# A transformer layer on eight cores: products of ones on TensorE before the first tile, and a new order of the second group's squares, norms and last tile

## The chip, the cores and the metric

The kernel runs on the 8 cores of one Trainium2 chip. Each core works through one element of the batch, and the cores exchange nothing. The time is the device time of one launch in microseconds (us), set by the slowest core. The profile is that of core 6, which was the slowest in the profiled execution.

## The reference

One layer in the pre-norm form on x of 8 x 2048 x 2048 float32. Of it, the start is what the change touches:

```python
h = _layernorm(x)                                   # (2048 tokens x 2048)
q = rmsnorm(h @ q_a_w, q_a_ln_w) @ q_b_w            # 2048 -> 1536 -> 16 heads x 192
kv_raw = h @ kv_a_w                                 # 2048 -> 512 + 16 x 64
kv_latent = rmsnorm(kv_raw[..., :512], kv_a_ln_w)
k_rope = kv_raw[..., 512:]
kv = kv_latent @ kv_b_w                             # k_nope and v of 16 heads
# causal attention with scores (q . k) * scale, softmax, @ o_w, added to x
# then a second layernorm and a mixture of 32 rank-16 experts, top 2, added to x
```

## The kernel before

Each engine has its program written out by hand, and semaphores order them. The arrays in SBUF are named AB (bfloat16 columns) and AF (float32 columns), the eight PSUM banks are PS. Tokens are cut into 16 tiles of 128 (index c) and 4 groups of 512 (index g); tile c belongs to group c // 4.

**Phase 1** is where the change lies. For each tile x is loaded (`load_xa`, 1 MB), VectorE computes mean and variance (`dve_stats`, L891 to L897), ScalarE computes the reciprocal root with Ln and Exp (`act_ln`, L1223 and L1226), and the tile is normalised to h: by ScalarE for tiles 0 to 2 (`act_norm`, L1250), by VectorE for the others (`dve_norm`, L907). TensorE turns h in two halves of eight transposes (`pe_tr`, L622) and ScalarE or VectorE copies each half to the operand HT (`act_tr`, L1238; the copies of L956). Tiles 12 to 15 are turned by DMA. Semaphore t_ev counts the copied halves. Tile 3 is the first one that VectorE normalises.

Then TensorE runs, for each group g, twelve blocks b = 0 to 11 (`pe_first`, L639). A block is 16 matmuls of 128 weights by 512 tokens that add up in one bank, and five banks (NBA) turn round. Block b of group 0 waits for its weights (w_in of block b), and block 0 of each group for all eight halves of the group (t_ev at 8(g+1)). ScalarE empties the bank (`act_first`): blocks 0 to 3 are the kv latent (L1264), 4 to 11 the rope part of k (L1269), which SyncE stores to memory (L375). VectorE adds up the squares of blocks 0 to 3 (`dve_kv_square`, L915 to L923). After block 5 TensorE sums them with one matmul of ones (L575), which waits for them (ks_rdy); ScalarE makes the reciprocal root (`act_kv_root`), and VectorE scales the latent (`dve_kv_latent`, L929).

While group g runs, the four tiles of group g+1 are prepared. Three tables say after which block: TR_AT after which block TensorE turns each tile and ScalarE copies it, LN_AT after which block ScalarE computes each root, both read as "after act_first of block b". In ScalarE's loop the order at one b is act_first, act_kv_root (b = 5), act_ln, act_tr. VectorE's order is written in `vector_program`. pe_tr of a tile past 3 waits until the copy of the same half of the tile before is done, since they share banks 6 and 7. X_BEHIND lists the weight blocks behind whose load GpSimd puts the loads of x tiles 4 to 7.

The loads go through two queues. GpSimd's (q0) takes weight blocks 0 to 13, tiles 4 to 7 and then the weights of head 0, in order. SyncE's (q1) takes tiles 0 to 3, and later tiles 8 to 11: 8 and 9 are issued after weight block 11 is in (w_in11, L368), 10 and 11 two stores further on, each after h of the tile four before it.

After group 3 comes phase 2 (q's latent, 48 blocks of L639), then the projections of head 0: four `kn` (L819), four `qr` of 12 matmuls (L830), `nk`, four `qn` and so on. For `nk` (L835) TensorE multiplies squares of k by ones: it waits for six squares (L1177), which VectorE computes in `dve_k_squares` after each `qr` part: one each for parts 0 and 1, two each for parts 2 and 3 (those of the rope part wait for kr_in0). Then follow the heads of attention and the output phase, which the change leaves alone.

Of the kernel before, what the change touches and what calls it, by code (L numbers as in the profile page):

```python
# [29 lines left out]
O_ONES = 256  # L30
# [9 lines left out]
O_W = 76416  # L40
# [58 lines left out]
NBA = 5  # L99

(S_MEAN, S_VAR, S_VARR, S_T0, S_RSTD, S_MEAN1, S_VAR1, S_VARR1, S_T01, S_RSTD1, S_NEGM1, S_ZR,
 S_S2G, S_DEN, S_REC, S_GA, S_F0, S_F1, S_F2) = range(19)
X_BEHIND = (5, 6, 7, 9)
TR_AT = ((6, 7, 9, 10), (4, 6, 8, 10), (), ())
LN_AT = ((4, 6, 8, 9), (0, 2, 4, 6), (0, 2, 4, 6), ())

SEMS = ("const", "ident", "set_rdy", "eps", "ha_mb", "ha_rdy", "small", "awb_pe", "aw_act", "x_in0", "x_in1", "x_in2", "x_in3",
        "xs_in0", "xs_in1", "xs_in2", "xs_in3",
        "w_in0", "w_in1", "w_in2", "w_in3", "w_in4", "w_in5", "w_in6", "w_in7", "w_in8", "w_in9",
        "w_in10", "w_in11", "w_in12", "w_in13", "ln_var", "ln_log", "ln_rstd", "h_rdy", "t_pe",  # L110
# [148 lines left out]
def build():  # L259
# [25 lines left out]
    with contextlib.ExitStack() as es:  # L285
# [5 lines left out]
        def B(off, w, p0=0, p1=128):  # L291
            return AB[p0:p1, off:off + w]
# [4 lines left out]
        def PB(b, o=0, w=512, p0=0, p1=128):  # L297
            return PS[p0:p1, 512 * b + o: 512 * b + o + w]
# [263 lines left out]


        def tensor_program(e):
            e.wait_ge(S["ident"], 16)
            for c in range(4):
                pe_tr(e, c)
            for g in range(4):
                for b in range(12):
                    pe_first(e, 12 * g + b, g, b)  # L570
                    if b == 5:
                        e.wait_ge(S["ks_rdy"], g + 1)
                        if g >= 1:
                            e.wait_ge(S["rk_log"], g)
                        e.matmul(PB(5), B(O_ONES, 128), B(P1_ACCB, 512), start=True, stop=True,  # L575
                                 skip_group_check=True).then_inc(S["ks_pe"], 1)
                    if b in TR_AT[g]:
                        pe_tr(e, 4 * g + 4 + TR_AT[g].index(b))
            e.wait_ge(S["small"], 32)
            e.matmul(PB(7, 0, NE), B(O_WAB, 128, 0, NE), B(O_ATTRB, NE, 0, NE),  # L580
                     start=True, stop=True, skip_group_check=True).then_inc(S["awb_pe"], 1)
            for b in range(12):
                for g in range(4):
                    pe_first(e, 48 + 4 * b + g, g, 12 + b)
            e.wait_ge(S["aw_act"], 1)

            for num, (kind, whose, part, size, _) in enumerate(GROUPS[0]):
                pe_proj(e, num, kind, whose, part, 0, size, size)
                if num == 3:
                    for g in range(4):  # L590
                        e.wait_ge(S["acc"], 41 + g)
                        e.matmul(PB(2 + g), B(O_ONES, 128), B(P2_ACCB + 512 * g, 512), start=True,
                                 stop=True, skip_group_check=True).then_inc(S["qs_pe"], 1)
            pe_scores(e, 0)
            for h in range(NH):
                for n in range(NS):
                    st = NS * h + n
                    if st + 1 < NS * NH:
                        pe_scores(e, st + 1)
                    for piece in FILL[h][n]:  # L600
                        pe_proj(e, *piece)
                    if h == NH - 1:
                        for g, k in O_FILL[n]:
                            pe_first_out(e, g, k)
                    if st >= 1:
                        pe_pv(e, st - 1)
            for g, k in O_FILL[NS]:
                pe_first_out(e, g, k)
            pe_pv(e, NS * NH - 1)

            for i in range(1, NTC - 1):
                pe_out_step(e, i)
            pe_out_end(e)

        def pe_tr(e, c):

            wait_h(e, c)
            for half in range(2):
                if c >= 4:
                    e.wait_ge(S["t_ev"], 2 * (c - 1) + half + 1)  # L620
                for k in range(8):
                    m = e.transpose(PBH(tr_bank(c, half), 128 * k, 128),  # L622
                                    B(HB(c) + 1024 * half + 128 * k, 128), B(O_ID, 128))
                m.then_inc(S["t_pe"], 1)

        def pe_first(e, n, g, w):

            if n >= NBA:
                e.wait_ge(S["a_ev"], n - NBA + 1)
            if g == 0:  # L630
                e.wait_ge(S[f"w_in{w_slot(w)}"], 16 * w_round(w))
            if w == 0 and g < 3:
                e.wait_ge(S["t_ev"], 8 * (g + 1))
            elif w == 0:
                e.wait_ge(S["ht_in0"], 32)
                e.wait_ge(S["ht_in1"], 32)
            s = O_W + 2048 * w_slot(w)
            for k in range(16):
                m = e.matmul(PB(n % NBA), B(s + 128 * k, 128), B(HT(g, k), 512),  # L639
                             start=(k == 0), stop=(k == 15), skip_group_check=True)  # L640
            m.then_inc(S["a_pe"], 1)

        def pe_out_step(e, i):

# [239 lines left out]
        def dve_stats(e, c):  # L884
            p = ln_at(c)
            if c // 4 == 1:
                e.wait_ge(S[f"xs_in{c % 4}"], 16)
            else:
                e.wait_ge(S[f"x_in{c % 4}"], 16 * max(c // 4, 1))
            for q in range(4):  # L890
                e.bn_stats(F(F_BN + 24 * (c % 2) + 6 * q, 6), XA(c)[:, 512 * q:512 * q + 512])  # L891
            e.drain()
            e.bn_aggr(F(F_ST + S_MEAN + p, 2), F(F_BN + 24 * (c % 2), 24))
            e.drain()
            if c < 3:
                e.tensor_scalar_mul(ST(S_MEAN + p), ST(S_MEAN + p), -1.0)
            e.tensor_scalar(ST(S_VARR + p), ST(S_VAR + p), 1e-5, None, ALU.add).then_inc(  # L897
                S["ln_var"], 1)
# [43 lines left out]

        def vector_program(e):
            e.memset(F(F_EPS, 1), 1e-6).then_inc(S["eps"], 1)
            e.memset(B(O_ONES, 128), 1.0)
            e.memset(B(O_OH, 64), 0.0)
            e.drain()
            e.memset(B(O_OH, 32, 0, 64), 1.0)
# [1 line left out]
            for c in range(4):  # L950
                dve_stats(e, c)
            dve_norm(e, 3)
            for c in (2, 3):
                for half in range(2):
                    e.wait_ge(S["t_pe"], 2 * c + half + 1)
                    e.tensor_copy(tr_to(c, half), PBH(tr_bank(c, half)).rearrange(  # L956
                        "p (f t) -> p f t", t=128)).then_inc(S["t_ev"], 1)
            e.wait_ge(S["const"], 48)
            for g in range(4):
                c = 4 * g + 4  # L960
                warm = g < 3
                for b in range(4):
                    if b in (0, 2) and g in (1, 2):
                        dve_stats(e, c + b // 2)
                        dve_norm(e, c + b // 2)
                    dve_kv_square(e, g, b)
                if g == 0:
                    for d in (c, c + 1):
                        dve_stats(e, d)
                        dve_norm(e, d)  # L970
                    dve_kv_latent(e, g)
                if warm:
                    dve_stats(e, c + 2)
                    dve_norm(e, c + 2)
                if g > 0:
                    dve_kv_latent(e, g)
                if warm:
                    dve_stats(e, c + 3)
                    dve_norm(e, c + 3)
# [12 lines left out]
            for num, (kind, whose, part, _, _) in enumerate(GROUPS[0]):  # L992
                dve_proj(e, num, kind, whose, part)
                if num == 0:
                    dve_q_sum(e, 47)
                if kind == "qr":
                    dve_k_squares(e, whose, part)
            dve_bias(e, 0)
            for h in range(NH):
                for n in range(NS):  # L1000
# [230 lines left out]
            return B(HT(g, 8 * half), 4096).rearrange("p (f t) -> p f t", t=512)[  # L1231
                :, :, 128 * i:128 * i + 128]

        def act_tr(e, c):

            for half in range(2):
                e.wait_ge(S["t_pe"], 2 * c + half + 1)
                e.activation(tr_to(c, half), PBH(tr_bank(c, half)).rearrange("p (f t) -> p f t", t=128),  # L1238
                             ACT.Copy).then_inc(S["t_ev"], 1)
# [41 lines left out]
        def scalar_program(e):  # L1281
            e.wait_ge(S["eps"], 1)
            act_load_roots(e)
            for c in range(3):
                act_ln(e, c)
                act_norm(e, c)
            act_ln(e, 3)
            act_tr(e, 0)
            act_tr(e, 1)
            for g in range(4):  # L1290
                c = 4 * g + 4
                for b in range(12):
                    act_first(e, g, b)
                    if b == 5:
                        act_kv_root(e, g)
                    if b in LN_AT[g]:
                        act_ln(e, c + LN_AT[g].index(b))
                    if b in TR_AT[g]:
                        act_tr(e, c + TR_AT[g].index(b))
# [154 lines left out]
```

## Time and profile before

| | us |
|---|---|
| runs (3) | 1477.41 median, 1476.61 to 1477.57 |
| the profiled execution | 1478.17 |
| its span on core 6, first to last instruction | 1476.6 |
| spans of the 8 cores | 1471.7 to 1476.6 |
| TensorE busy | 1439.4 (97%) |
| VectorE, ScalarE, GpSimd busy | 700.6, 518.4, 168.7 |

The whole span is TensorE's, but for its first 27 us, a few waits up to 114 us, one near 393 us and the last 17 us. A time in a row is counted from the span's start. A matmul's duration in a row holds its way through the array; how fast they follow one another is read from the length of a merged piece and its count.

### The profile page before, as it was taken

The numbers are of one execution on the slowest core, as the hardware profiler recorded it, in microseconds if no ns is written. First come the engines' busy times: TensorE is split into PE (matmuls) and PEld (weight loads), VectorE is DVE, ScalarE is ACT, GpSimd is POOL, SyncE is SP. The second block draws the span as 40 slices with busy tenths as digits, with TensorE's granted clock in tenths as the row PEclk, the third lists the DMA queues.
The fourth block names the chain that finished last, engine by engine and source line by source line (L and its number), as shares of the span: only waits on it lengthen the run. The fifth ranks groups of instructions, "written<-read, shape, count | busy, mean of one in ns | idle before, by whom it ended". The sixth has DMA issues, their size and how long they took to land.

```text
span 1476.6 us, 28342 instructions; the slowest of 8 cores (1471.7 to 1476.6 us)
## 1 busy us (share of the span) xinstructions
PE 1439.4 (97%) x9697; PEld 762.7 (52%) x9697; DVE 700.6 (47%) x1442; ACT 518.4 (35%) x916; POOL 168.7 (11%) x358
## 2 busy tenths in 40 slices
PE   4999999999999999999999999999999999999998
PEld 2444444444355655556656565565655444444443
DVE  4655313433454444454444544445442555556555
ACT  3423221111145555555555555555566000000001
POOL 3000000000211111211112111221122000000000
PEclk9999999999999999999999999999999999999999
DMA  9965551000773202232022220322269776667523
GB/s 209 225 178 150 112 106 30 1 0 1 129 133 51 37 16 44 37 51 37 12 48 37 48 37 12 51 37 37 37 136 173 139 178 147 153 147 175 139 79 100
DMA packets 141095, 128.13 MB, mean 87 GB/s; under 512 B 117920, under 2 KB 122144, under 8 KB 135072
## 3 DMA queue, kind: packets, MB, share of 16 engines
q1 hardware_dynamic: 127472, 83.19, 22.9%
q0 software_dynamic: 13488, 43.14, 18.3%
q8 instruction: 85, 1.39, 0.4%
q14 instruction: 50, 0.41, 0.1%
HBM read 115.70 MB, written 29.36 MB: 98 GB/s over the span
## 4 chain that ended last, share of the span: by engine, by line
PE 89%; DMA 5%; DVE 2%; issue 1%; DVEq 1%; SPq 1%; ACT 1%; POOL 0%; ACTq 0%; POOLq 0%
PE PS L639 18%; PE PS L830 17%; PE PS L767 13%; PE PS L876 9%; PE PS L852 8%; PE PS L854 8%; PE PS L824 4%; PE PS L706 4%; PE PS L819 4%; PE PS L797 3%; DMA AB<-wab 3%; DMA AB<-x 1%; PE PS L835 1%; PE PS L753 1%; DVE AF L891 1%
## 5 line engine op out<-in xcount | busy, mean ns | idle before, releaser
L1327 ACT ACTIVATE AB<-PS,AF 128x512 bf16<-128x512 f32 (+3 forms) x640 | 396.7, 623 | 328.1 <-PE PS L854 311.3
L639 PE MATMUL PS<-AB 128*128 128x512 bf16 x1536 | 336.3, 381 | 1.6 <-DVE AB L956 0.9
L830 PE MATMUL PS<-AB 128*128 128x512 bf16 x1152 | 312.9, 381 | 0.0
L639 PEld LDWEIGHTS PS<-AB 128*128 128x128 bf16 x1536 | 150.3, 98 | 182.6 <-issue 5.3
L876 PEld LDWEIGHTS PS<-AB 128*128 128x128 bf16 x2176 | 167.0, 98 | 127.3 <-issue 18.1
L876 PE MATMUL PS<-AB 128*128 128x129 bf16 x2176 | 228.2, 220 | 0.0
L852 PE MATMUL PS<-AB 128*128 128x512 bf16 (+3 forms) x640 | 222.0, 347 | 0.7 <-ACT AB L1327 0.5
L854 PE MATMUL PS<-AB 128*128 128x512 bf16 (+3 forms) x640 | 222.1, 347 | 0.0
L767 PE MATMUL PS<-AB 128*128 128x512 bf16 x960 | 216.0, 379 | 0.0
L1150 DVE TENSOR_TENSOR AB<-PS,AB 128x512 bf16<-128x512 f32 x96 | 66.4, 692 | 256.6 <-PE PS L830 256.6
L533 POOL TENSOR_TENSOR AB<-AB 128x128 bf16<-128x128 bf16 x256 | 114.2, 451 | 579.0 <-ACT AB L1327 578.4
L830 PEld LDWEIGHTS PS<-AB 128*128 128x128 bf16 x1152 | 111.1, 98 | 118.7 <-issue 8.4
L767 PEld LDWEIGHTS PS<-AB 128*128 128x128 bf16 x960 | 92.8, 98 | 111.6
L1177 DVE TENSOR_TENSOR AB<-AB 128x512 bf16<-128x512 bf16 x224 | 99.4, 478 | 13.0 <-PE PS L835 1.7
L988 DVE TENSOR_SCALAR AB<-PS,AF 128x512 bf16<-128x512 f32 x48 | 36.1, 751 | 119.4 <-PE PS L639 119.4
L1380 ACT ACTIVATE AF<-PS,AF 128x32 f32<-128x32 f32 x16 | 4.6, 288 | 204.1 <-DVE AF L1051 204.1
L1310 ACT ACTIVATE AB<-PS 128x512 f32<-128x512 f32 x48 | 28.7, 597 | 135.2 <-DVE AB L988 135.2
L824 PE MATMUL PS<-AB 128*128 128x128 bf16 x1024 | 75.2, 219 | 0.3 <-DVE AB L1150 0.2
L824 PEld LDWEIGHTS PS<-AB 128*128 128x128 bf16 x1024 | 65.6, 98 | 18.2 <-issue 0.9
L819 PE MATMUL PS<-AB 128*128 128x512 bf16 x256 | 70.9, 379 | 1.6 <-DVE AB L1145 1.4
L852 PEld LDWEIGHTS PS<-AB 128*128 128x128 bf16 x640 | 62.6, 98 | 7.7 <-issue 1.3
L1034 DVE SCALAR_TENSOR_TENSOR AB<-PS,AF,AB 128x512 f32<-128x512 f32 x64 | 47.4, 747 | 38.2 <-PE PS L797 37.9
(107 smaller groups left out, 1047.1 us busy)
## 6 DMA issues: line engine op xcount, KB each, us to landing
AB<-x SPq DMA_DIRECT2D x28, 1024.0 KB, 8.4
out<-AB SPq DMA_DIRECT2D x14, 1024.0 KB, 6.1
AB<-wab POOLq DMA_DIRECT2D x24, 512.0 KB, 12.8
AB<-ow POOLq DMA_DIRECT2D x16, 512.0 KB, 22.8
attn_spill<-AB SPq DMA_DIRECT2D x64, 128.0 KB, 2.1
AB<-qbn POOLq DMA_DIRECT2D x16, 384.0 KB, 9.0
AB<-x POOLq DMA_DIRECT2D x4, 1024.0 KB, 29.8
AB<-kvb POOLq DMA_DIRECT2D x16, 256.0 KB, 7.5
```

The lines of the kernel that those rows point to most:

```text
L533: e.tensor_tensor(dg, dg, B(O_KEEP, 128), ALU.mult).then_inc(S["mask_rdy"], 1)
L639: m = e.matmul(PB(n % NBA), B(s + 128 * k, 128), B(HT(g, k), 512), start=(k == 0), stop=(k == 15), skip_group_check=True)
L767: m = e.matmul(PB(n % 3), B(at_base(i) + 128 * k, 128), B(ow_at(k) + 512 * g, 512), start=(k == 0), stop=(k == 15), skip_group_check=True)
L819: m = e.matmul(PB(bank), B(A_W[b] + 128 * k, 128), B(O_KVLAT + 2048 * part + 512 * k, 512), start=(k == 0), stop=(k == size - 1), skip_gro ...
L824: m = e.matmul(PB(bank, 128 * t, 128), B(O_KVLAT + 2048 * part + 512 * kk + 128 * t, 128), B(A_W[b] + 512 + 128 * kk, 128), start=(k == 0) ...
L830: m = e.matmul(PB(bank), B(w + 128 * k, 128), QLAT(part, k), start=(k == 0), stop=(k == size - 1), skip_group_check=True)
L852: e.matmul(PB(st % 2, o, w), B(A_KN[b] + 128 * j, 128), B(A_QN[b] + q0, w), start=True, stop=False, skip_group_check=True)
L854: e.matmul(PB(st % 2, o, w), B(A_KR[b] + 128 * j, 128), B(A_QR[(h // 2) % 2] + q0, w), start=False, stop=True, skip_group_check=True).then ...
L876: m = e.matmul(PB(2 + 2 * (gen % 2) + i // 2, 129 * (i % 2), 129), B(p + 128 * i, 128), B(A_V + 2112 * (h % 2) + 132 * j, 129), start=(j = ...
L1150: e.tensor_tensor(dst, PB(bank), RSTQ(part), ALU.mult).then_inc(S["pj_ev"], 1)
L1177: e.tensor_tensor(B(A_SQ + o, w), B(of, w), B(of, w), ALU.mult).then_inc(S["sq_rdy"], 1)
L1327: e.activation(B(A_P + 512 * (st % NP) + o, w), PB(st % 2, o, w), ACT.Exp, bias=F(F_NB + h % 2, 1), scale=SCALE).then_inc(S["exp_act"], 1)
```

## The change

TensorE gets 150 products of ones by ones (128 x 128 each) as soon as VectorE has written the ones, and 60, 24, 12 and 12 more behind the transposes of tiles 0 to 3. They write to bank 7 (the last twelve to bank 0) and nothing reads them. ScalarE copies tile 0's transposes right after it normalised tile 0, and one half of tile 2; VectorE copies three halves in place of four. Tile 7's load goes behind weight block 11 in place of 9, and its turn from behind block 10 of group 0 into group 1: the first three blocks of group 1 run on tokens 0 to 383, with the turn of tile 7 after the second of them, and then on tokens 384 to 511. In group 1 VectorE does all four squares ahead of tile 9's statistics and norm, and scales the latent ahead of tile 10's norm in place of behind it. Last, the squares of k for head 0 are each done one `qr` part earlier.

```diff
-X_BEHIND = (5, 6, 7, 9)
-TR_AT = ((6, 7, 9, 10), (4, 6, 8, 10), (), ())
-LN_AT = ((4, 6, 8, 9), (0, 2, 4, 6), (0, 2, 4, 6), ())
+X_BEHIND = (5, 6, 7, 11)
+TR_AT = ((6, 7, 9, 11), (4, 6, 8, 10), (), ())
+LN_AT = ((4, 6, 8, 11), (2, 5, 7, 8), (0, 2, 4, 6), ())
...
         def tensor_program(e):
+            e.wait_ge(S["ones"], 1)
+            pe_warm(e, 150, 7)
             e.wait_ge(S["ident"], 16)
             for c in range(4):
                 pe_tr(e, c)
+                pe_warm(e, (60, 24, 12, 12)[c], 7 if c < 3 else 0)
             for g in range(4):
                 for b in range(12):
-                    pe_first(e, 12 * g + b, g, b)
+                    if g == 1 and b == 0:
+                        for d in range(3):
+                            pe_first_part(e, 12 + d, 1, d, 0, 384)
+                            if d == 1:
+                                pe_tr(e, 7)
+                        for d in range(3):
+                            pe_first_part(e, 12 + d, 1, d, 384, 512)
+                    if g != 1 or b > 2:
+                        pe_first(e, 12 * g + b, g, b)
...
+        def pe_warm(e, count, bank):
+
+            for _ in range(count):
+                e.matmul(PB(bank, 0, 128), B(O_ONES, 128), B(O_ONES, 128), start=True, stop=True,
+                         skip_group_check=True)
+
...
+        def pe_first_part(e, n, g, w, t0, t1):
+
+            if t0 == 0:
+                e.wait_ge(S["a_ev"], n - NBA + 1)
+            if w == 0 and t0 == 0:
+                e.wait_ge(S["t_ev"], 8 * g + 6)
+            if w == 0 and t0 > 0:
+                e.wait_ge(S["t_ev"], 8 * g + 8)
+            s = O_W + 2048 * w_slot(w)
+            for k in range(16):
+                m = e.matmul(PB(n % NBA, t0, t1 - t0), B(s + 128 * k, 128),
+                             B(HT(g, k) + t0, t1 - t0), start=(k == 0 and t0 == 0),
+                             stop=(k == 15 and t1 == 512), skip_group_check=True)
+            if t1 == 512:
+                m.then_inc(S["a_pe"], 1)
...
-            for c in (2, 3):
-                for half in range(2):
+            for c, half in ((2, 0), (3, 0), (3, 1)):
...
                 for b in range(4):
-                    if b in (0, 2) and g in (1, 2):
+                    if b == 0 and g in (1, 2) or b == 2 and g == 2:
                         dve_stats(e, c + b // 2)
                         dve_norm(e, c + b // 2)
                     dve_kv_square(e, g, b)
                 if g == 0:
-                    for d in (c, c + 1):
-                        dve_stats(e, d)
-                        dve_norm(e, d)
+                    dve_stats(e, c)
+                    dve_norm(e, c)
+                if g < 2:
+                    dve_stats(e, c + 1)
+                    dve_norm(e, c + 1)
+                if g == 0:
                     dve_kv_latent(e, g)
                 if warm:
                     dve_stats(e, c + 2)
+                    if g == 1:
+                        dve_kv_latent(e, g)
                     dve_norm(e, c + 2)
-                if g > 0:
+                if g >= 2:
                     dve_kv_latent(e, g)
...
                 if kind == "qr":
-                    dve_k_squares(e, whose, part)
+                    for p in ((0, 1), (2,), (3,), ())[part]:
+                        dve_k_squares(e, whose, p)
...
             for c in range(3):
                 act_ln(e, c)
                 act_norm(e, c)
+                if c == 0:
+                    act_tr(e, 0)
             act_ln(e, 3)
-            act_tr(e, 0)
             act_tr(e, 1)
+            act_tr(e, 2, (1,))
```

## Rows read from the trace of the kernel before

**Rows 1.** The page's first line: span and cores.
```profile
span 1476.6 us, 28342 instructions; the slowest of 8 cores (1471.7 to 1476.6 us)
```

**Rows 2.** Waits, 20 to 130 us: waiting line <- releaser: us in total, times, longest.
```profile
PE PS L622 <- ACT AB L1238: 2.7, 4, 1.6
PE PS L575 <- DVE AB L923: 1.6, 1, 1.6
PE PS L639 <- DMA AB<-wab: 0.6, 1, 0.6
```

**Rows 3.** Timeline, 0 to 60 us: start, us, engine, line, operation, count [idle before].
```profile
11.78 2.09 ACT L1250 ACTIVATE AB<-AB,AF 128x2048 bf16<-128x2048 f32 x1
14.02 1.86 PE L622 MATMUL PS<-AB 128*128 128x128 bf16 x16 [14.02 <-ACT AB L1250]
...
22.96 3.75 ACT L1238 ACTIVATE AB<-PS 128x1024 bf16<-128x1024 bf16 x4
23.23 1.35 DVE L907 TENSOR_SCALAR AB<-AB,AF 128x2048 bf16<-128x2048 f32 x1 [0.77 <-ACT AF L1226]
24.49 2.05 DVE L956 COPY AB<-PS 128x1024 bf16<-128x1024 bf16 x3
...
27.52 23.39 PE L639 MATMUL PS<-AB 128*128 128x512 bf16 x96 [0.94 <-DVE AB L956]
```

**Rows 4.** Windows: span, PE, PEld, DVE, ACT, POOL busy, granted clock, DMA share, GB/s.
```profile
27.50:32.60 5.10, 5.08 (x13) 1.75 (x14) 0.00 (x0) 0.00 (x0) 2.90 (x6) 1.00 1.03 168
32.60:50.70 18.10, 18.10 (x85) 8.24 (x84) 8.28 (x14) 3.39 (x7) 0.00 (x0) 1.00 1.02 252
...
394.00:398.00 4.00, 4.00 (x15) 1.50 (x12) 0.69 (x1) 0.00 (x0) 0.00 (x0) 0.57 1.06 159
```

**Rows 5.** Timeline of TensorE, 0 to 130 us.
```profile
54.42 1.06 PE L622 MATMUL PS<-AB 128*128 128x128 bf16 x16
...
59.66 7.07 PE L639 MATMUL PS<-AB 128*128 128x512 bf16 x32
...
68.25 3.61 PE L639 MATMUL PS<-AB 128*128 128x512 bf16 x16 [0.63 <-DMA AB<-wab]
...
72.60 20.88 PE L639 MATMUL PS<-AB 128*128 128x512 bf16 x96
...
122.90 7.29 PE L639 MATMUL PS<-AB 128*128 128x512 bf16 x33
```

**Rows 6.** DMA issues from 22.8 to 23.0 us: count, KB, us to landing.
```profile
AB<-wab POOLq DMA_DIRECT2D x1, 512.0 KB, 35.3
```

**Rows 7.** DMA issues from 25.1 to 25.3 us.
```profile
AB<-x POOLq DMA_DIRECT2D x1, 1024.0 KB, 39.5
```

**Rows 8.** The chain that ended last, 0 to 260 us: start, us, what.
```profile
26.17 45.43 DMA AB<-wab
...
71.73 11.93 DMA AB<-x
```

**Rows 9.** Timeline of all engines, 59 to 125 us.
```profile
83.76 2.47 DVE L891 BATCH_NORM_STATS2 AF<-AB 128x6 f32<-128x512 f32 x4 [12.76 <-DMA AB<-x]
...
87.56 1.35 DVE L907 TENSOR_SCALAR AB<-AB,AF 128x2048 bf16<-128x2048 f32 x1 [0.77 <-ACT AF L1226]
```

**Rows 10.** Groups by form, 400 to 600 us: the narrower matmul of attention.
```profile
L852 PE MATMUL PS<-AB 128*128 128x384 bf16 x17 | 5.5, 326 | 0.0
```

**Rows 11.** Timeline, 370 to 410 us: around the product of k's squares.
```profile
391.75 0.69 DVE L1150 TENSOR_TENSOR AB<-PS,AB 128x512 bf16<-128x512 f32 x1 [0.96 <-PE PS L830]
...
393.52 0.61 PE L835 MATMUL PS<-AB 128*32 128x512 bf16 x8 [1.95 <-DVE AB L1177]
...
394.07 12.22 PE L830 MATMUL PS<-AB 128*128 128x512 bf16 x48
```

**Rows 12.** Waits of TensorE on core 5, whole span.
```profile
PE PS L639 <- DMA AB<-wab: 2.5, 2, 2.2
```

**Rows 13.** Windows of core 1, 380 to 400 us.
```profile
380.00:400.00 20.00, 18.05 (x90) 7.97 (x89) 8.90 (x18) 4.73 (x8) 7.39 (x14) 1.00 1.03 156
```

More of the change, by code:

```diff
@@ L102 @@
  S_S2G, S_DEN, S_REC, S_GA, S_F0, S_F1, S_F2) = range(19)
-X_BEHIND = (5, 6, 7, 9)
-TR_AT = ((6, 7, 9, 10), (4, 6, 8, 10), (), ())
-LN_AT = ((4, 6, 8, 9), (0, 2, 4, 6), (0, 2, 4, 6), ())
-SEMS = ("const", "ident", "set_rdy", "eps", "ha_mb", "ha_rdy", "small", "awb_pe", "aw_act", "x_in0", "x_in1", "x_in2", "x_in3",
+X_BEHIND = (5, 6, 7, 11)
+TR_AT = ((6, 7, 9, 11), (4, 6, 8, 10), (), ())
+LN_AT = ((4, 6, 8, 11), (2, 5, 7, 8), (0, 2, 4, 6), ())
+SEMS = ("const", "ident", "ones", "set_rdy", "eps", "ha_mb", "ha_rdy", "small", "awb_pe", "aw_act", "x_in0", "x_in1", "x_in2", "x_in3",
         "xs_in0", "xs_in1", "xs_in2", "xs_in3",
@@ L576, in tensor_program @@
                                  skip_group_check=True).then_inc(S["ks_pe"], 1)
-                    if b in TR_AT[g]:
+                    if b in TR_AT[g] and b < 11:
                         pe_tr(e, 4 * g + 4 + TR_AT[g].index(b))
@@ L944, in vector_program @@
             e.memset(F(F_EPS, 1), 1e-6).then_inc(S["eps"], 1)
-            e.memset(B(O_ONES, 128), 1.0)
+            e.memset(B(O_ONES, 128), 1.0).then_inc(S["ones"], 1)
             e.memset(B(O_OH, 64), 0.0)
@@ L1232, in tr_to, with act_tr @@
                 :, :, 128 * i:128 * i + 128]
-        def act_tr(e, c):
-            for half in range(2):
+        def act_tr(e, c, halves=(0, 1)):
+            for half in halves:
                 e.wait_ge(S["t_pe"], 2 * c + half + 1)
```

## The prediction, made before the result was known

> **What bounds the kernel now.** I first read the spans: all cores end within 5 us of one another, and the slowest, core 6, is the one shown [rows 1]. Its profiled execution took 1478.17 us, 1.57 more than its span and 0.76 more than the median of 1477.41. Then I read what TensorE waits for in the stretch that the change touches [rows 2]: everything after 130 us but one place near 393 us is matmul after matmul, so a microsecond taken out of TensorE's queue early stays out, unless a load is then late. Third, the timeline of the start [rows 3]: tile 0 is normalised by 13.87, its transposes run at 14.02, and the first block starts at 27.52, once tile 3 (normalised by VectorE from 23.23 to 24.58) is turned and copied. Fourth, the pace. In the first 5.10 us of block 0 twelve matmuls of 512 tokens pass, one per 427 ns; from 32.6 us 84 pass in 18.10 us, one per 216 ns [rows 4]. The windows give the granted clock as 1.00 for both, but the one pace is 512 columns at 1.2 GHz and the other that at 2.4 GHz. Transposes tell the same: sixteen take 1.86 us at 14.02 and 1.06 us at 54.42 [rows 3, 5]. Last I read the loads: the first use of block 10 waits 0.63 us for its weights [rows 2, 5], so the loads are just behind TensorE's pace, and a faster TensorE will meet them.
>
> **Part 1, the start.** The 150 products begin at about 1.4 us. At the slow pace (107 ns each) for some 5 us, as in block 0, and then at 56 ns (15 steps of 56 and a last one of 219 ns make the 1.06 us), they end at 1.4 + 5 + 103 x 0.056 = 12.2, ahead of tile 0 at 13.87. So they delay nothing, and transposes take 1.06 in place of 1.86 us. ScalarE now copies tile 0 (3.75 / 4 = 0.94 us a half [rows 3]) ahead of tile 1's root: copies 14.65 to 16.5, tile 1's norm ends 1.1 later than before (19.65), tile 2's at 22.8, tile 3's root about 23.4 and its norm on VectorE 23.5 to 24.9, which is 0.3 later. The products behind the transposes (60 x 0.056 = 3.4, 24: 1.3, 12: 0.7 us) fit in the gaps between tiles, so TensorE turns tile 3 from 24.95 to 25.85. VectorE has three copies of 0.69 in place of four, one behind the other and each half turned by then: 24.9 + 3 x 0.69 = 27.0. Blocks start at 27.05, 0.47 earlier; the twelve last products end at 26.5, just inside. If the clock stays up, the twelve slow matmuls save 12 x 0.211 = 2.53 us more. Together 3.0 us.
>
> **Part 2, what the loads leave of it.** Before, blocks 0 to 7 with two turns and the matmul of ones took 59.66 - 27.52 = 32.14 us. Less 2.53 they take 29.6, so TensorE wants block 8 at 56.7. Its weights land at 22.86 + 35.3 = 58.2 [rows 6] (issued up to 1 us later now, but a queue with 35 us in it doesn't feel that). So TensorE waits 1.5 us, and of the 3.0 only 1.4 are left (58.25 against 59.66). This cover also makes the clock cheap: if all twelve stay slow, block 8 starts at 59.2, which costs 1.0 us and not 2.5.
>
> Block 10 no longer has tile 7 ahead of it. That tile landed at 25.13 + 39.5 = 64.6 and weight block 11 at 26.17 + 45.43 = 71.6 [rows 7, 8]; one slot of the queue is 3.5 us. New: block 10 lands about 64.7 (wanted 66.0), block 11 about 68.15 (wanted 69.45), tile 7 about 71.6 to 71.9. Blocks 8 to 11 with one turn: 58.25 + 4 x 3.453 + 0.89 = 72.95. The three blocks in two pieces: 384 tokens take 326 - 379 + 216 = 163 ns each [rows 10], 16 x 163 = 2.6 us a block, and 128 tokens 16 x 56 = 0.9 us. That is 3.5 us a block for 3.45, +0.15 in all. From tile 8's landing to the end of its norm 83.76 to 88.91 pass, 5.15 us [rows 9], so tile 7 is ready at 77.1; TensorE asks at 72.95 + 5.2 = 78.1. It is covered by 1.0 us. The copies by ScalarE end at 80.6, the pieces of 128 start at 81.6. Block 3 of group 1 starts at 84.3; before, at 72.60 + 4 x 3.453 = 86.4 [rows 5]. **Gain so far 2.1 us.**
>
> SyncE's loads of tiles 8 and 9 hang on block 11 and so start 3.5 us earlier. Tile 8 landed 11.93 us after that [rows 8]: now 80.1. Tile 11's load waits for tile 7's norm (77.1, before 74.7) and holds two k stores behind it, which nobody needs before 99 us; tile 11 itself is needed at about 107, and landed before at 97.
>
> **Part 3, the rest of group 1.** Before, it ran from 86.4 to 122.90 + 3.45 = 126.35, 39.95 us, though nine blocks, four turns and the matmul of ones are 31.1 + 3.6 + 0.2 = 34.9. The rest are the waits of 1.57 (squares), 2.7 (copies between halves) [rows 2] and the broken rhythm of three turns. New, step by step: tile 8's root waits for block 2 (84.9), norm 85.65 to 87.0; squares 87.0 to 92.1; TensorE asks for them at 95.55, so the 1.57 goes. Tile 9's root sits behind block 5 and the kv root (97.7), its norm ends 99.7, TensorE asks at 99.2: this order brings back 0.55 us. Tile 10: root behind block 7, norm ends 106.9, asked at 107.55. Tile 11: statistics to 109.95, norm to 112.0, asked at 115.35. Copies are each done before the next turn. Group 2 starts at 119.75: 35.4 us for 39.95. **Gain 4.55.** What comes after is tied to TensorE's own progress (x loads of tiles 12 to 15, weights of phase 2), and moves with it; nothing waits there in the trace.
>
> **Part 4, the squares of k.** The last `qr` product ends at 391.57. TensorE waits 1.95 us for two squares, runs `nk` at 393.52 and `qn` at 394.07 [rows 11]. After that the granted clock is 0.57 for 4 us [rows 4]: nine matmuls at 427 ns, 1.9 us lost. With the squares one part earlier all six are done at about 390.8. `nk` starts at once; `qn` waits until VectorE emptied the last `qr` bank, 391.75 + 0.69: it starts at 392.5, 1.57 earlier. With so short a wait I expect no slow matmuls. **Gain 3.45**, on cores whose clock fell, as core 6's; core 1 had the same wait, kept 1.00 [rows 13] and gains 1.57.
>
> **Sum.** 2.1 + 4.55 + 3.45 = 10.1 us for core 6: span 1466.5, median of runs 1477.4 - 10.1 = 1467.3. The other cores don't set another end: those whose weights land later (core 5 waits 2.5 us [rows 12]) start group 2 about 1.2 us later than core 6 but come from spans that are shorter by 0.7 to 5.
>
> **Rivals.** *B, the products don't carry the clock to block 0.* Between the transposes TensorE now idles 1.2, 0.9 and 0.5 us. For it: sixteen transposes and a short run of products each time. Against it: waits of up to 1.6 us [rows 2] around 100 us left the pace at 216 ns. Price, by the cover of part 2: 1.0 us, 1468.3. This is where the Trainium skill speaks against the change: "TensorE: Matmul & The Clock Gate", section "HAM oscillation", tells of a kernel whose short runs of matmuls between waits for data each start at the slow clock; by it the price is that of B.
>
> *C, tile 7 shares the engines with tiles 8 to 10.* It used to be in the queue alone; now SyncE issues 2 to 3 MB as its slot begins. With equal shares it takes 2 x 3.45 and lands at 75.0, is ready at 80.2, and TensorE waits 2.1 us with nothing to do behind the turn: 1469.4. For it: the loads are the limit up to 90 us. Against: tile 8 itself took 11.93 us for 1 MB, well over the 6.9 of an equal share, so GpSimd's queue gets more than half. "DMA: Bandwidth & Descriptors" in the Trainium skill, section "Queues, rings and completion order", says that a DMA engine takes turns between the queues that it has work for; by it C would be the case.
>
> *D, group 1's waits move on.* The roots stand two blocks later in ScalarE's order, each with about 0.6 us to spare. If every norm is late by a piece, 1 to 3 of the 4.55 us come back: 1469.3.
>
> *E, slower.* The clock stays down through all products and transposes. Then 150 products last to 17.5, each later set (60 x 0.107 = 6.4 us and so on) is on the path, and blocks start at 36.5, 9 us later than now. Group 1's fourth block starts 8.3 later than before, parts 3 and 4 give back 8.0: 1477.7. From one more block at the slow pace (3.4 us) on it is slower: 1481. Against it: twelve matmuls raised the clock in block 0.
>
> *F, the wait at the squares goes and the clock falls all the same.* Before it TensorE also waits 0.6 us for a bank at 378, and core 1 shows that the fall doesn't follow from the 1.95 us alone. Then 1.9 us stay: 1469.2.
>
> **How the numbers follow.** Forecast as summed 0.56, B 0.13, C 0.12, D 0.09, F 0.07, E 0.03. The last 17 us run on each core at a clock that differs by about 1 us, and the start by up to 1 us (spans of 1471.7 to 1476.6), which I add on both sides; two rivals together reach 1471.5, and no waits at all at tile 9 with earlier weights 1464. So 1464.0 to 1471.5. About 0.2% (3 us) is what a measurement of this kernel can tell from no change: faster means under 1474.5. All cases but E are: faster 0.95, same 0.03, slower 0.02.
>
> **What would show it.** Part 1: transposes of tiles 1 to 3 at 1.06 us, block 0 at 216 ns per matmul from about 27.05. Part 2: a wait of about 1.5 us for the weights ahead of block 8, none ahead of block 10, none ahead of tile 7's turn. Part 3: no wait at L575, one of about 0.5 at tile 9's turn, group 2 at about 119.8. Part 4: no wait of L835, a granted clock of 1.00 from 380 to 400. The prediction is wrong if tile 7 lands after 73, if tile 8 lands after 86, or if blocks start later than before.

## The result, and the profile after

The changed kernel takes 1472.1 us in the median of five runs (1470.86 to 1477.9), the one before 1477.57. The ratio is 0.9971, with a 95% interval of 0.9959 to 0.9983: 4.3 us faster (2.5 to 6.1), where 10.1 was forecast, with a range of 1464.0 to 1471.5. (The medians lie 5.5 us apart; the one run of 1477.9 weighs in the ratio.) Run again on the chip of the experiments it took 1471.26 against 1477.11, ratio 0.9960 (0.9947 to 0.9973), 5.9 us. In some executions the cores of one die show a lower granted clock and take some per cent longer; every median, ratio and mean of cores here leaves these out.

Page of the changed kernel, its first line; it answers to [rows 1]:

```profile
span 1476.4 us, 28956 instructions; the slowest of 8 cores (1465.3 to 1476.4 us)
```

This execution took 1477.9 us, the longest of the five; the other four lie between 1470.86 and 1472.43. Spans of four of its cores, with the mean granted clock:

```profile
core 3: 1466.0 us, clock 0.997
...
core 5: 1469.7 us, clock 0.997
core 6: 1465.3 us, clock 1.000
core 7: 1476.4 us, clock 0.997
```

Core 6, whose rows the prediction used, went from 1476.6 to 1465.3, 11.3 us shorter (forecast 10.1). Not all of this is the change's, as is read below. What sets the time is the slowest of eight, and that is another core now. First core 6, TensorE's timeline, 0 to 130 us (line numbers shifted: L629 are the products of ones, L639 the turns, L656 a whole block, [rows 5] answer):

```profile
1.51 11.07 PE L629 MATMUL PS<-AB 128*128 128x128 bf16 x150 [1.51 <-DVE AB L978]
...
26.98 20.88 PE L656 MATMUL PS<-AB 128*128 128x512 bf16 x96 [0.42 <-DVE AB L988]
...
58.38 7.08 PE L656 MATMUL PS<-AB 128*128 128x512 bf16 x32 [1.61 <-DMA AB<-wab]
...
84.47 7.07 PE L656 MATMUL PS<-AB 128*128 128x512 bf16 x32
...
100.10 1.05 PE L639 MATMUL PS<-AB 128*128 128x128 bf16 x16 [0.55 <-DVE AB L940]
...
116.59 11.60 PE L656 MATMUL PS<-AB 128*128 128x512 bf16 x53
```

The products end at 12.6, ahead of tile 0's turn. Block 0 starts at 26.98 at the fast pace (96 matmuls in 20.88 us; before, 23.39 [rows 3]). Block 8 waits 1.61 us for its weights, block 3 of group 1 starts at 84.47, the turn of tile 9 waits 0.55 us, and group 2 starts at 116.59 + 3.45 = 120.0. The prediction had 27.05, 1.5, 84.3, 0.55 and 119.75.

Same core, timeline around the squares of k, as [rows 11] (L868 is `nk`, L863 the `qn` behind it):

```profile
385.19 0.61 PE L868 MATMUL PS<-AB 128*32 128x512 bf16 x8
...
386.38 10.52 PE L863 MATMUL PS<-AB 128*128 128x512 bf16 x48 [0.57 <-DVE AB L1188]
```

No wait for squares, one of 0.57 us for the bank, and 48 matmuls in 10.52 us where they took 12.22. By their end core 6 is 406.29 - 396.90 = 9.4 us ahead of the kernel before. Far behind, the same sixteen turns of the output phase, first before, then after:

```profile
1454.13 1.06 PE L693 MATMUL PS<-AB 128*128 128x128 bf16 x16
```

```profile
1444.47 1.06 PE L726 MATMUL PS<-AB 128*128 128x128 bf16 x16
```

From there to the end it took 22.5 us before and takes 20.8 now, so 1.6 of the 11.3 us come from a stretch in which the change does nothing. Now core 5 of the same execution, TensorE's timeline and below it the windows around it:

```profile
59.37 9.84 PE L656 MATMUL PS<-AB 128*128 128x512 bf16 x32 [3.25 <-DMA AB<-wab]
```

```profile
55.00:60.00 5.00, 1.75 (x20) 1.17 (x18) 3.92 (x8) 2.43 (x3) 0.00 (x0) 0.82 1.09 202
60.00:65.00 5.00, 5.00 (x13) 1.80 (x12) 0.00 (x0) 0.00 (x0) 0.00 (x0) 0.50 1.04 172
```

Block 8's weights come at 59.4, TensorE has waited 3.25 us for them, and the granted clock is then 0.50, the 1.2 GHz level: 32 matmuls take 9.84 us in place of 7.07. This core's last block of group 1 starts at 120.34, 3.75 us behind core 6: 0.99 us is the later start of block 8, nearly all the rest the slow matmuls. Last, core 7, all engines and TensorE around 1150 us:

```profile
1116.41 30.30 SPq L476 DMA_TRANSPOSE AB<-attn_spill  x2
...
1152.51 0.58 PE L739 MATMUL PS<-AB 128*128 128x512 bf16 x1 [5.07 <-DMA AB<-AB]
```

Two DMA transposes kept SyncE's queue for 30.3 us (22.4 on core 6), the next one was late, TensorE waited 5.07 us, and its matmuls started slow. From `nk` to its end core 7 took 1089.0 us, the other seven 1080.1 to 1081.8, so this cost about 8 us. It is code that the change leaves alone; none of the other nine runs of the changed kernel took more than 1472.75 us.

### The profile page after: what moved, and what is told of

The parts are those of the page before. It is cut to its first block, busy times and chain, and to the rows that moved or that the text cites. A ratio compares the mean times of both kernels' runs of the same rounds, so it can differ in the third digit from the quotient of the medians.

```text
span 1476.4 us, 28956 instructions; the slowest of 8 cores (1465.3 to 1476.4 us)
## 1 busy us (share of the span) xinstructions
PE 1451.6 (98%) x10003; PEld 778.7 (53%) x10003; DVE 699.6 (47%) x1441; ACT 519.5 (35%) x917; POOL 168.6 (11%) x358
## 4 chain that ended last, share of the span: by engine, by line
PE 91%; DMA 4%; SPq 3%; DVE 1%; issue 1%; ACT 1%; DVEq 0%; POOL 0%; ACTq 0%; POOLq 0%
PE PS L656 20%; PE PS L863 17%; PE PS L800 13%; PE PS L909 8%; PE PS L885 8%; PE PS L887 8%; PE PS L739 4%; PE PS L857 4%; PE PS L852 4%; PE PS L830 3%; SPq L476 2%; DMA AB<-wab 2%; PE PS L868 1%; DMA AB<-x 1%; PE PS L670 1%
## 5 line engine op out<-in xcount | busy, mean ns | idle before, releaser
L656 PE MATMUL PS<-AB 128*128 128x512 bf16 x1488 | 323.6, 379 | 3.8 <-DMA AB<-wab 3.4
L863 PE MATMUL PS<-AB 128*128 128x512 bf16 x1152 | 311.2, 379 | 0.6 <-DVE AB L1188 0.6
L656 PEld LDWEIGHTS PS<-AB 128*128 128x128 bf16 x1488 | 145.0, 98 | 177.6 <-issue 4.8
L800 PE MATMUL PS<-AB 128*128 128x512 bf16 x960 | 216.0, 379 | 0.0
L863 PEld LDWEIGHTS PS<-AB 128*128 128x128 bf16 x1152 | 110.7, 98 | 118.0 <-issue 6.6
L852 PE MATMUL PS<-AB 128*128 128x512 bf16 x256 | 71.1, 379 | 1.6 <-DVE AB L1183 1.4
L739 PE MATMUL PS<-AB 128*128 128x512 bf16 x256 | 66.3, 386 | 5.1 <-DMA AB<-AB 5.1
## 6 DMA issues: line engine op xcount, KB each, us to landing
AB<-ow POOLq DMA_DIRECT2D x16, 512.0 KB, 25.1
```

Source lines behind the costliest of these rows:

```text
L739: e.matmul(PB(u), B(h2t + 128 * k, 128), B(P_UA + 512 * k, 512), start=(k == 0), stop=(k == 15), skip_group_check=True)
L800: m = e.matmul(PB(n % 3), B(at_base(i) + 128 * k, 128), B(ow_at(k) + 512 * g, 512), start=(k == 0), stop=(k == 15), skip_group_check=True)
L852: m = e.matmul(PB(bank), B(A_W[b] + 128 * k, 128), B(O_KVLAT + 2048 * part + 512 * k, 512), start=(k == 0), stop=(k == size - 1), skip_gro ...
L863: m = e.matmul(PB(bank), B(w + 128 * k, 128), QLAT(part, k), start=(k == 0), stop=(k == size - 1), skip_group_check=True)
```

## The experiments

Two theories. **L**: the loads set the start. Block 8 waits for its weights, and where it waits about 3 us the clock falls behind it and costs about 2.8 us more on that core, which then is the slowest, so that what the products bring is given back on the core that counts. **P**: the products bring their 2.5 us, and what is missing was lost to disturbances like that of core 7.

Each figure is a median, with the ratio to runs of the kernel before on the same chip (1476.52, 1477.11 and 1477.91 us in the three sets). As the slowest core is a matter of chance, I also give "mean of cores": the mean span of the eight cores over the timed runs, against that of the kernel before in the same set. For the kernel before it was 1473.6, 1473.7 and 1474.35 in the three sets.

**e1, the changed kernel without products.**

```diff
-            pe_warm(e, 150, 7)
...
-                pe_warm(e, (60, 24, 12, 12)[c], 7 if c < 3 else 0)
```

> The changed kernel without the 258 products of ones, all else as it is. Theory L (the loads set the start: block 8 waits for its weights, and where it waits about 3 us the clock falls after it and 2.8 us more are lost on that core, which then is the slowest): transposes of tiles 0 to 3 and the first 12 matmuls go back to the slow pace, block 0 still starts within 1 us, block 8 starts at about 59.7 on most cores (1.4 later than with products) with a wait of 0 to 1 us, and no core falls to the slow clock after it; the slowest core hardly changes, so the time is within 1.5 us of the changed kernel's 1472.1. Theory P (the products bring their full 2.5 us, and the missing microseconds come from disturbances in the output phase that have nothing to do with the start): 2.5 us slower than the changed kernel, 1474.5 or more.

Measured: 1469.97 us, ratio 0.9965 (0.9952 to 0.9977), mean of cores -6.2 us. No difference from the kernel with products is clear of the noise (e5: 0.9960, -5.8). TensorE's timeline of core 5, then core 3 and core 0:

```profile
27.16 22.56 PE L653 MATMUL PS<-AB 128*128 128x512 bf16 x96 [0.94 <-DVE AB L985]
```

```profile
28.15 20.88 PE L653 MATMUL PS<-AB 128*128 128x512 bf16 x96 [0.94 <-DVE AB L985]
```

```profile
59.12 3.40 PE L653 MATMUL PS<-AB 128*128 128x512 bf16 x15 [1.32 <-DMA AB<-wab]
```

Block 0 is slow again on five cores (22.56 us for 20.88 on core 5), but on cores 0, 3 and 6 it runs fast without any product; why there is open. The wait at block 8 is gone on six cores and at most 1.32 us on the other two; no core's clock falls behind it. L's forecast came, the 2.5 us of P didn't.

**e2, the wait covered.**

```diff
+                    if g == 0 and b == 8:
+                        e.wait_ge(S["a_ev"], 4)
+                        pe_warm(e, 24, 3)
```

> The changed kernel with 24 more products of ones (1.4 us) right ahead of block 8, where TensorE waits for weights. Theory L: the products fill the wait, so that nothing is later on a core with a wait of 1.4 us and the idle stretch of the late cores shrinks from 3.3 to 1.9 us; no core has a granted clock under 1.00 between 58 and 70 us, the mean span stays and the slowest core is 1 to 2.5 us faster: 1470 to 1471. Theory P: no change beyond 0.5 us either way.

Measured: 1469.81 us, ratio 0.9953 (0.9940 to 0.9966), mean of cores -6.85. Core 1, TensorE's timeline:

```profile
27.45 20.88 PE L659 MATMUL PS<-AB 128*128 128x512 bf16 x96 [0.42 <-DVE AB L991]
...
59.30 7.07 PE L659 MATMUL PS<-AB 128*128 128x512 bf16 x32 [0.72 <-DMA AB<-wab]
```

What is left of the wait behind the cover is 0.72 us at most, and no core's clock falls at block 8. As the cover itself takes time, this says that no weights were very late here, so a late load was not put to the test; 1.0 us of gain on e5 is inside the intervals.

**e3, the products alone on the kernel before.** The last twelve, behind tile 3, are left out, and ScalarE copies in its old order.

```diff
+            e.wait_ge(S["ones"], 1)
+            pe_warm(e, 150, 7)
...
+                pe_warm(e, (60, 24, 12, 0)[c], 7)
```

> The kernel before with the products (150, 60, 24 and 12 of them) and nothing else. Theory L: block 0 runs at the fast pace and block 8 waits 1 to 3 us for its weights, block 10 waits again, and starts at the 68.2 us that its weights allow: time within 0.7 us of before. Theory P: 2.5 to 3.3 us faster than before.

Measured: 1477.75 us, ratio 1.0006 (0.9997 to 1.0015), mean of cores +0.7. TensorE's timeline of core 3, then core 5, then core 4:

```profile
26.19 20.88 PE L648 MATMUL PS<-AB 128*128 128x512 bf16 x96 [1.34 <-DVE AB L965]
...
59.13 7.07 PE L648 MATMUL PS<-AB 128*128 128x512 bf16 x32 [3.15 <-DMA AB<-wab]
...
68.59 3.61 PE L648 MATMUL PS<-AB 128*128 128x512 bf16 x16 [1.49 <-DMA AB<-wab]
```

```profile
69.77 5.30 PE L648 MATMUL PS<-AB 128*128 128x512 bf16 x16 [3.43 <-DMA AB<-wab]
```

```profile
28.12 22.25 PE L648 MATMUL PS<-AB 128*128 128x512 bf16 x96 [1.34 <-DVE AB L965]
```

On five cores, core 3 among them, block 0 is fast, and what it gains is waited for at blocks 8 and 10; on cores 1, 2, 5 and 7 the clock falls behind one of these waits (core 5: 5.30 us for a block of 3.61). On cores 0, 4 and 5 block 0 is slow all or part of the way in spite of the products, behind a wait of 1.34 to 1.72 us. So this run speaks against P, but not all its cores had the gain that was to be tested.

**e4, the squares of k alone.**

```diff
-                    dve_k_squares(e, whose, part)
+                    for p in ((0, 1), (2,), (3,), ())[part]:
+                        dve_k_squares(e, whose, p)
```

> The kernel before with only the squares of k for head 0 one part earlier. By part 4 of the prediction: no wait of L835 on the squares near 391 us, one of 0.6 us for the bank right after, granted clock 1.00 from 380 to 400 on every core; 1.6 us less on cores that did not fall before and 3.45 on those that did, so 2 to 3.5 us faster in all, about 1474.5. The rival (the clock falls all the same): 1.6 us faster on every core.

Measured: 1475.39 us, ratio 0.9987 (0.9978 to 0.9997), mean of cores -1.65. Core 6, timeline, and core 3, window:

```profile
391.42 0.61 PE L835 MATMUL PS<-AB 128*32 128x512 bf16 x8
392.60 10.52 PE L830 MATMUL PS<-AB 128*128 128x512 bf16 x47 [0.57 <-DVE AB L1151]
```

```profile
380.00:400.00 20.00, 19.43 (x97) 8.49 (x95) 9.16 (x19) 4.66 (x8) 7.39 (x14) 1.00 1.05 161
```

The wait of 1.95 became one of 0.57, 1.4 us less, and every core keeps 1.00. Before, three of eight cores fell there in the profiled execution, which would give 1.4 + 3/8 x 1.9 = 2.1 for the mean; 1.65 came. e3 and e6 leave this code as it was: all their cores wait the same 1.95 us, and two and none of eight fall. With these five falls in 24 the sum is 1.8.

**e5, the changed kernel again,** for the comparison on one chip.

> The changed kernel itself, once more and on the same chip as the next three. Theory L: start of group 2 between 119 and 124 us, the latest core one that waited about 3 us ahead of block 8 and fell to the slow clock after it; about 1.5 us above its version without products or with the wait covered, 5 to 6 us below the kernel before. Theory P (the time of 1472.1 came from disturbances in the output phase): on another day the full 10 us show, 1466.5.

Measured: 1471.26 us, ratio 0.9960, mean of cores -5.8. TensorE's timeline of cores 2, 7 and 4, one line each, and a window of core 2:

```profile
59.07 10.02 PE L656 MATMUL PS<-AB 128*128 128x512 bf16 x32 [3.35 <-DMA AB<-wab]
```

```profile
59.62 8.75 PE L656 MATMUL PS<-AB 128*128 128x512 bf16 x32 [3.64 <-DMA AB<-wab]
```

```profile
58.00 7.07 PE L656 MATMUL PS<-AB 128*128 128x512 bf16 x32 [2.15 <-DMA AB<-wab]
```

```profile
60.00:65.00 5.00, 5.00 (x13) 1.65 (x12) 0.00 (x0) 0.00 (x0) 0.00 (x0) 0.50 1.08 185
```

Four of eight cores fell at block 8 (0, 1, 2 and 7); they end at 1468.3 to 1469.7 us, the other four at 1466.2 to 1469.1. Over both profiles of the changed kernel TensorE waited there on all sixteen cores, 1.15 to 3.64 us. Of the seven waits over 2.2 us five were followed by the slow clock, of the nine shorter ones none. The time is 5.9 us below the kernel before, as L has it, and not the 1466.5 of P.

**e6, the new order of group 1 alone.** Edit: the hunks of `vector_program` for g = 0 to 2 and LN_AT[1], on the kernel before.

```diff
-LN_AT = ((4, 6, 8, 9), (0, 2, 4, 6), (0, 2, 4, 6), ())
+LN_AT = ((4, 6, 8, 9), (2, 5, 7, 8), (0, 2, 4, 6), ())
```

> The kernel before with only the new order in group 1 (all four squares ahead of tile 9, the latent ahead of tile 10's norm, ScalarE's roots behind blocks 2, 5, 7 and 8). By part 3 of the prediction the wait at L575 and the waits for copies go and one of 0.5 us at tile 9's turn comes: 4 to 4.5 us faster than before on every core. The rival D of the prediction: 1 to 3 us of them come back.

Measured: 1472.87 us, ratio 0.9971 (0.9960 to 0.9982), 4.2 us, mean of cores -3.8. Core 5, TensorE's timeline through group 1 (L575 is the matmul of ones that waits for the squares):

```profile
98.73 0.38 PE L575 MATMUL PS<-AB 128*128 128x512 bf16 x1
98.94 3.62 PE L639 MATMUL PS<-AB 128*128 128x512 bf16 x16
103.10 1.05 PE L622 MATMUL PS<-AB 128*128 128x128 bf16 x16 [0.55 <-DVE AB L907]
```

The waits for squares and for copies are gone, tile 9's of about 0.55 us is the only one on every core. This one part is most of the change's gain.

**e7, tile 7 loaded and turned as before, in the changed kernel.**

```diff
-X_BEHIND = (5, 6, 7, 11)
-TR_AT = ((6, 7, 9, 11), (4, 6, 8, 10), (), ())
-LN_AT = ((4, 6, 8, 11), (2, 5, 7, 8), (0, 2, 4, 6), ())
+X_BEHIND = (5, 6, 7, 9)
+TR_AT = ((6, 7, 9, 10), (4, 6, 8, 10), (), ())
+LN_AT = ((4, 6, 8, 9), (2, 5, 7, 8), (0, 2, 4, 6), ())
```

(and group 1's first blocks whole)

> The changed kernel with tile 7's load behind block 9 and its turn behind block 10 again, and group 1's blocks whole. Theory L: block 10 waits about 2.2 us for its weights at 68.2 us, so block 3 of group 1 starts at 86.3 in place of 84.4 and all ends 1.9 us later than the changed kernel. If the move of tile 7 bought nothing (its own lateness or the cost of the pieces ate it): the same time within 0.5 us.

Measured: 1472.08 us, ratio 0.9962 (0.9948 to 0.9976), mean of cores -5.2, 0.55 less gained than in e5. TensorE's timeline of core 0, then core 5, then core 7:

```profile
58.88 6.85 PE L649 MATMUL PS<-AB 128*128 128x512 bf16 x31 [2.35 <-DMA AB<-wab]
...
67.67 3.61 PE L649 MATMUL PS<-AB 128*128 128x512 bf16 x15 [1.04 <-DMA AB<-wab]
```

```profile
59.51 8.75 PE L649 MATMUL PS<-AB 128*128 128x512 bf16 x32 [2.07 <-DMA AB<-wab]
```

```profile
61.20 7.07 PE L649 MATMUL PS<-AB 128*128 128x512 bf16 x32 [3.85 <-DMA AB<-wab]
```

The second wait, ahead of block 10, is there as L says, on every core: 0.16 to 1.93 us, 1.14 in the mean and not 2.2. It is 0.16, 0.30 and 0.54 us on the three cores whose clock fell at block 8 (3, 2 and 5). The expected 1.9 us didn't show. The count under e5 is no rule either: here core 5 falls after a wait of 2.07 us, and core 7 doesn't after 3.85.

**e8, both tiles behind the weights,** the version that L suggests: tiles 6 and 7 are loaded behind weight block 11, and the first four blocks of group 1 run in three pieces (tokens 0 to 255, 256 to 383, 384 to 511) with the turns of tiles 6 and 7 in the first two. Tiles 8 to 11 are loaded once tile 6 is in. The main parts of the edit (X_BEHIND, TR_AT, LN_AT and ScalarE's roots and copies of the two tiles change with it):

```diff
+                if w == 11:
+                    for c in (6, 7):
+                        wait_h(e, c - 4)
+                        load_xa(e, c)
...
-                            e.wait_ge(S["w_in11"], 16)
+                            e.wait_ge(S["xs_in2"], 16)
...
+                        for t0, t1, tile in ((0, 256, 6), (256, 384, 7), (384, 512, 0)):
+                            for d in range(4):
+                                pe_first_part(e, 12 + d, 1, d, t0, t1)
+                                if d == 1 and tile:
+                                    pe_tr(e, tile)
```

> A version with both tiles 6 and 7 loaded behind weight block 11 and four blocks of group 1 in three pieces (tokens 0 to 255, then tile 6's 128, then tile 7's 128), the turns between them; tiles 8 to 11 loaded once tile 6 is in. Theory L: weight blocks 8 to 11 land one 1 MB slot (3.5 us) earlier, TensorE waits for none of them on any core and doesn't fall, group 0 ends at about 70.5 us in place of 72.9, and block 4 of group 1 starts at about 86.5 in place of 88: 1.5 us faster than the changed kernel on an ordinary core, 3 to 4 on a late one, so 2 to 3 us faster in time. Against: if tile 7 or its copies are late behind tiles 8 and 9, TensorE waits ahead of the last pieces and the gain is 0.

Measured: 1467.68 us, ratio 0.9936 (0.9921 to 0.9950), 9.4 us less than before, mean of cores -8.7. Core 1, the slowest, TensorE's timeline (L673 are the pieces):

```profile
58.03 13.98 PE L659 MATMUL PS<-AB 128*128 128x512 bf16 x64
71.85 3.66 PE L673 MATMUL PS<-AB 128*128 128x256 bf16 x32
75.34 1.06 PE L642 MATMUL PS<-AB 128*128 128x128 bf16 x16
76.23 5.44 PE L673 MATMUL PS<-AB 128*128 128x256 bf16 x64
81.52 1.06 PE L642 MATMUL PS<-AB 128*128 128x128 bf16 x16
82.41 5.63 PE L673 MATMUL PS<-AB 128*128 128x128 bf16 x96
```

Blocks 8 to 11 run without a wait on every core (13.98 us here), and no clock falls there on any. The eight spans lie between 1463.8 and 1465.6. It beats both kernels.

**e9, e8 without the products.** Edit as in e1.

> The version with tiles 6 and 7 behind block 11 (e8), without the products of ones. Theory L: with the loads out of the way the products must now show what they are worth: block 0 begins with about 12 matmuls at 427 ns, nothing downstream waits for weights, and all ends 1.5 to 2.5 us later than e8: 1469.5 to 1470. Against L: the products are worth nothing in themselves, and e9 equals e8 within 0.5 us.

Measured: 1469.82 us, ratio 0.9945 (0.9931 to 0.9958), mean of cores -7.7, 1.0 less than e8. TensorE's timeline of core 7, then core 2:

```profile
27.98 22.51 PE L656 MATMUL PS<-AB 128*128 128x512 bf16 x96 [0.94 <-DVE AB L988]
...
59.24 13.98 PE L656 MATMUL PS<-AB 128*128 128x512 bf16 x64
```

```profile
28.06 20.88 PE L656 MATMUL PS<-AB 128*128 128x512 bf16 x96 [0.94 <-DVE AB L988]
```

With the loads out of the way the products are worth 1.0 us in the mean and 1.3 in the ratio, below the 1.5 to 2.5 that L said. The rows fit this: without products block 0 is slow on cores 1, 5, 6 and 7 only, by 1.6 to 2.4 us, and fast on the other four, so that the mean loss is 1.0. The intervals of e8 and e9 overlap, and each was compared with its own set.

**e10, order and squares on the kernel before** (the edits of e4 and e6).

> The kernel before with the new order of group 1 and the earlier squares of k, without products and with tile 7 loaded and turned as before. Theory L: the two remaining parts (products, tile 7's move) bring at most 1 us to the slowest core, so this is 5 to 6 us faster than before, 1471 to 1472, the same as the changed kernel. By the prediction it would be 8.0 us faster (4.55 and 3.45), and the rest 2.1.

Measured: 1471.27 us, ratio 0.9964 (0.9952 to 0.9977), mean of cores -6.0: the changed kernel's time. Products and tile 7's move bring nothing on top that these runs can tell. Waits of core 5, 20 to 130 us:

```profile
PE PS L639 <- DMA AB<-wab: 4.0, 2, 2.6
```

**e11, e8 with the turns of tiles 9 and 10 one block later.**

```diff
-TR_AT = ((6, 7), (4, 6, 8, 10), (), ())
+TR_AT = ((6, 7), (4, 7, 9, 10), (), ())
```

> e8 with group 1's turns of tiles 9 and 10 one block later (behind blocks 7 and 9). The wait of 0.74 us for tile 9's norm goes, nothing else changes, as each turn still has a block between it and the next: 0.7 us faster than e8, 1467.0.

Measured: 1468.09 us, ratio 0.9930 (0.9914 to 0.9945), mean of cores -9.7, 1.0 better than e8. The wait at tile 9's turn is gone. In the time it can't be told from e8.

## Why the prediction was wrong, point by point

**Part 1, the start: as forecast on core 6, and nothing of it in the time.** All steps are in its rows. But with or without the products the time is the same within the intervals (e1 and e10 against e5), and alone they bring nothing (e3, ratio 1.0006). The term of 2.53 us was core 6's: over the cores of the kernel before, block 0 took 22.16 to 23.39 us for 20.88, and in e1 and e9 it ran fast without products on three and four of eight.

**Part 2, the loads: the step that failed.** The prediction took "only 1.4 are left" from core 6 and said that "the other cores don't set another end", those with late weights starting group 2 "about 1.2 us later". Core 6 gained 1.28 us at block 8 (59.66 to 58.38), but it was the second latest of the eight to reach it. In the mean of the eight cores block 8 started at 59.18 before, and at 58.93 and 59.08 in the two profiles of the changed kernel: 0.1 to 0.25 us. The lateness of core 5 was sized about right, as its block 8 starts 0.99 us behind core 6's. What was put at nothing is the clock. After a wait of 3.25 us its matmuls took 2.77 us longer, and its last block of group 1 starts 3.75 and not 1.2 behind core 6's. [rows 12] had shown that core 5 waits up to 2.2 us for weights even with the slower start; core 7 of the same trace waits 2.10 us. And part 4 had read from [rows 4] that the clock can fall after a wait and what it costs, but part 2 didn't use it. The move of tile 7 was to keep block 10 from waiting. Put back (e7), that wait came back, 1.14 us in the mean, but the mean of cores grew by 0.55 only, and the ratio can't tell the two apart.

**Part 3, the order of group 1: right.** Forecast 4.55, on core 6 39.95 became 120.04 - 84.47 = 35.6 us, 4.4. Alone it gives 4.2 (e6; 3.8 in the mean of cores), with the wait of 0.55 us at the place that was named.

**Part 4, the squares: mechanism right, size off.** The term was 1.57 + 1.9 = 3.45. `qn` now waits 0.57 us for its bank, where the sum left about 0.4, so 1.4 was gained and not 1.57. The 1.9 (1.70 on core 6) counts only on the cores that fell, three of eight in that profile and five of 24 over three profiles (before, e3, e6). In all 1.65 in the mean of cores and 1.9 in the ratio: 1.8 us of the forecast's 10.1 are missing here, about as many as in part 2.

**The sum.** 2.1 + 4.55 + 3.45 was core 6's own sum. Its rows give 1.9 + 4.4 + 3.1 = 9.4 for it; that its span shrank by 11.3 is luck, mostly in the last 22 us. As a forecast for the slowest of eight the sum chose the core that had most to gain: one that asked late for block 8, and that had fallen near 393. By the means of cores: 3.8 (order) + 1.65 (squares) + 0 (products and tile 7) = 5.45, for 5.8 measured.

**The rivals.** B (the products don't carry the clock to block 0) didn't occur in the changed kernel: block 0 ran at the fast pace on all 16 cores of its two profiles. In e3, with twelve products fewer and a longer wait ahead of block 0, it occurred on three of eight cores, so it is not refuted for products as such. The Trainium skill ("TensorE: Matmul & The Clock Gate", section "HAM oscillation") tells of short runs of matmuls that each start at the slow clock after a wait for data. Core 6's turns at the start don't bear that out: 1.05 us each after waits of 0.6 to 1.3 us. Core 5's block 8 does, after 3.25 us. C (tile 7 shares the engines) didn't show: no core of the first profile waits at its turn. D was 0.55 us, as in the sum. E and F didn't occur. The mishap of core 7 at 1152 us was in no rival; it touched one run in five of the first comparison, and e5 without such a run still is at 0.9960.

## What to carry to other kernels

Before pricing an earlier start, write down for every core when the data of the next blocks land: a gain ahead of a load that is just in time is turned into a wait, and a wait may cost a second time through the clock. Where eight cores run the same program, sum for the core with the latest loads, and by the mean of the cores, not for the one in the profile. Here, moving another 1 MB out of the way of the loads that are waited for brought 2.9 us in the mean of cores with the products (e8 against e5) and 1.5 without them (e9 against e1), where making the engine faster ahead of the loads had brought nothing that could be told.

## What the runs showed of the hardware

- In the two profiles of the changed kernel the granted clock fell after waits of 2.30, 2.50, 3.25, 3.35 and 3.64 us ahead of block 8, and not after 2.89 and 3.35 on two other cores. In e7 it fell after 2.07 us on one core and not after 3.85 on another, and near 393 us a wait of 1.95 us was followed by a fall on 5 of 24 cores. A wait of that size is a risk, not a certainty, and its length alone doesn't decide. A fall ahead of block 8 cost 1.5 (8.53 us against 7.07) to 2.95 us (10.02).
- Products of ones raise the clock as other matmuls do: 150 of 128 columns took 9.78 to 11.36 us on the eight cores of the first profile, where all at 107 ns would be 16 us and all at 56 ns 8.6, so they begin slow and end fast. The windows give 1.00 from the start. At the first rise the granted clock in the windows can't be relied on; the pace can.
- With all 258 products and 0.42 or 0.64 us of wait ahead of it, block 0 ran fast on all 48 cores of six profiles (the changed kernel twice, e2, e7, e8, e11). Without the last twelve and with 1.34 to 1.72 us of wait (e3) it did on five of eight.
- The same two DMA transposes held SyncE's queue for 19.6 to 23.3 us on 15 of 16 cores and 30.3 on one, which was enough to stop TensorE for 5 us.
